# Relative attention: position tables made inside the layernorm, steps split last, blanks in another order

**Profiler page.** One profiled execution on the slowest core, in us unless ns is written; L12 is line 12 of the kernel. 1 busy time (PEld: TensorE's weight loads), 2 busy tenths in 40 slices (PEclk: granted clock), 3 DMA queues, 4 the chain that ended last, 5 costly groups with the idle time before them and its releaser, 6 DMA issues. The chain is left out here.

```text
span 2803.7 us, 64145 instructions
## 1 busy us (share of the span) xinstructions
PE 2424.5 (86%) x25861; PEld 1600.8 (57%) x25861; DVE 2077.3 (74%) x3811; ACT 1585.5 (57%) x4086; POOL 269.5 (10%) x278
## 2 busy tenths in 40 slices
PE   6888888888888888888994999999998887999777
PEld 5666676666666676674442666666642332332376
DVE  6899898899999989892124777788727775886465
ACT  3566666666667666665334777777641113667344
POOL 0000000000000000000011101100003342110342
PEclk9999999999999999999996999999999998999889
DMA  5111111110111111002007998999510003220421
GB/s 188 32 33 25 25 32 33 32 32 18 32 32 33 33 32 32 17 17 72 0 12 198 229 250 227 229 244 236 130 37 2 0 0 108 70 74 20 176 70 65
DMA packets 205727, 219.50 MB, mean 78 GB/s; under 512 B 32966, under 2 KB 191446, under 8 KB 199990
## 3 DMA queue, kind: packets, MB, share of 16 engines
q1 hardware_dynamic: 202400, 209.59, 28.5%
q0 software_dynamic: 2400, 4.95, 0.5%
q10 hardware_dynamic: 633, 0.85, 0.1%
HBM read 137.96 MB, written 79.79 MB: 78 GB/s over the span
## 5 line engine op out<-in xcount | busy, mean ns | idle before, releaser
L3003 DVE TENSOR_REDUCE dl_ZO<-dl_XP 128x64 f32<-128x128 f32 (+6 forms) x448 | 219.7, 491 | 15.4
L2116 ACT ACTIVATE da_AB<-ps 128x384 f32<-128x384 f32 x256 | 124.7, 491 | 137.7 <-PE ps L1963 134.1
L2578 PE MATMUL ps<-dl_ST,ident 128*128 128x512 f32 x416 | 187.8, 595 | 0.0
L2998 DVE TENSOR_TENSOR dl_XP<-dl_ZO,dl_G 128x128 f32<-128x128 f32 (+5 forms) x384 | 177.1, 461 | 13.2
L1596 DVE TENSOR_REDUCE ra_top<-ps 128x1 f32<-128x512 f32 x256 | 159.2, 680 | 36.1 <-PE ps L1362 35.2
L2126 ACT ACTIVATE da_E<-ps,da_top 128x512 f32<-128x512 f32 x256 | 176.2, 688 | 15.3 <-DVE da_top L2273 14.8
L2270 DVE TENSOR_TENSOR ps<-ps,da_window 128x192 f32<-128x192 f32 (+1 forms) x256 | 101.2, 395 | 111.5 <-PE ps L1986 107.2
L2273 DVE TENSOR_REDUCE da_top<-ps 128x1 f32<-128x512 f32 x256 | 177.0, 691 | 8.8
L1496 ACT ACTIVATE ra_PT<-ps 128x512 f32<-128x512 f32 x256 | 136.0, 601 | 61.0 <-PE ps L1393 60.7
L1993 PE MATMUL ps<-ident,da_E 128*128 128x128 f32 x1024 | 168.7, 288 | 1.3 <-ACT da_E L2126 1.3
L2512 PEld LDWEIGHTS ps<-X,dl_taps_v 128*128 128x128 f32 x1088 | 140.3, 210 | 16.6 <-issue 10.9
(11 more groups left out here) (416 smaller groups left out, 5932.2 us busy)
## 6 DMA issues: line engine op xcount, KB each, us to landing
da_bands<-da_AB SPq DMA_DIRECT2D x128, 384.0 KB, 3.8
dl_Abc<-dl_ends SPq DMA_DIRECT2D x64, 512.0 KB, 6.3
da_window<-da_bands SPq DMA_DIRECT2D x128, 192.0 KB, 4.4
da_across<-da_bands SPq DMA_DIRECT2D x128, 192.0 KB, 4.4
da_parts<-da_split SPq DMA_DIRECT2D x64, 96.0 KB, 3.4
ra_parts<-ra_split SPq DMA_DIRECT2D x16, 384.0 KB, 3.7
rf_We<-in_rf_We SPq DMA_DIRECT2D x1, 4608.0 KB, 22.8
da_K<-da_parts SPq DMA_DIRECT2D x16, 256.0 KB
```

The costliest lines, as they stand in the source:

```text
L2116: eng.activation(AB[:, j % STAGES, h, :, :], ps[:, band_bank(v), 0:2 * BAND].rearrange("p (k x) -> p k x", k=2), ACT.Copy)\
L2578: eng.matmul(ps[:, UPDATES[r], :], c.ident[:, :], quarters[:, r, :, :], start=True, stop=alone)
L2998: link(eng.tensor_tensor(XP[:, :, :, SB - t:], seen.unsqueeze(1).to_broadcast([P, 2, I, t + 1]), G[:, x:x + 2, keys][:, ::-1, :].unsqueeze ...
L3003: link(eng.tensor_reduce(ZO[:, to:to + 1 + (2 * I - 1) * CH:CH].rearrange("p (k i) -> p k i", k=2), XP[:, :, :, SB - 1 - t:], AXX, ALU.add))
```

**Old kernel.**

| what | us |
|---|---|
| median of 3 runs | 2801.14 |
| the profiled execution's own time | 2805.52 |
| its span in the trace | 2803.7 |
| TensorE (PE) busy, share of span | 2424.5 (86%) |
| VectorE (DVE) busy | 2077.3 (74%) |
| ScalarE (ACT) busy | 1585.5 (57%) |
| GpSimd (POOL) busy | 269.5 (10%) |
| layernorm ahead of the attention starts | near 1457 |
| attention block starts | near 1471 |
| first band products | 1498.3 |
| first scores | 1519.07 |

**Task.**

```python
rel = jnp.arange(t)[None, :] - jnp.arange(t)[:, None]
rel_pos = jnp.clip(rel + ATT_SPAN, 0, 2 * ATT_SPAN - 1)
p2c_pos = jnp.clip(-rel + ATT_SPAN, 0, 2 * ATT_SPAN - 1)
scores = jnp.einsum('bhqd,bhkd->bhqk', Q, K) * scale
pos_key = (rel_emb @ Wpk.T + bpk).reshape(2 * ATT_SPAN, N_HEADS, D_K)
c2p = jnp.einsum('bhqd,shd->bhqs', Q, pos_key) * scale
c2p = jnp.take_along_axis(c2p, rel_pos[None, None, :, :], axis=-1)
pos_query = (rel_emb @ Wpq.T + bpq).reshape(2 * ATT_SPAN, N_HEADS, D_K)
p2c = jnp.einsum('bhkd,shd->bhks', K, pos_query) * scale
p2c = jnp.swapaxes(jnp.take_along_axis(p2c, p2c_pos[None, None, :, :], axis=-1), -1, -2)
probs = jax.nn.softmax(scores + c2p + p2c, axis=-1)
```

**Patch.** Products and VectorE work for the position tables move from the start of the attention into the layernorm, between its normalisations; TensorE's filler products there change from five to eight, four of them behind the product with `chosen`. Blanks: AT and the second half of the ones move to GpSimd, QU goes from the layernorm to a late place on VectorE, and the zeros of QL go to ScalarE's place behind the eight table packs. `pack_tables` now runs ahead of the blanks of `across`. For every batch, GpSimd splits the steps behind the keys and queries instead of ahead, and their write follows that of the queries.

```diff
 layernorm, TensorE:
+            if tensor_tables:
+                eng.wait_ge(centred, base + B)
+                tensor_tables(eng)
+            else:
                 (the five filler products, as before)
 layernorm, VectorE:
             for b in range(B):
+                if vector_tables:
+                    vector_tables(eng, b)
                 eng.wait_ge(rstd, base + b + 1)
...
+        def relative_tensor_tables(eng):
+            eng.wait_ge(s["loaded"], 16 * len(pairs))
+            eng.matmul(ps[:, 1, 0:P], Wp[:, 0, :], rel[:, 0, :], start=True, stop=True)
+            eng.matmul(ps[:, 1, P:2 * P], Wp[:, 1, :], rel[:, 1, :], start=True, stop=True).then_inc(s["projected"], 1)
+            for _ in range(4):
+                eng.matmul(ps[:, 3, :], c.ones_mean[:, :], c.R[:, 0, :], start=True, stop=True)
+            eng.wait_ge(s["tables"], CHOSEN)
+            eng.matmul(ps[0:HEADS, 2, 0:BAND], chosen[:, :], tables[:, 0, :], start=True, stop=True).then_inc(s["projected"], 1)
+            for _ in range(4):
+                eng.matmul(ps[:, 3, :], c.ones_mean[:, :], c.R[:, 0, :], start=True, stop=True)
+        def relative_vector_tables(eng, b):
+            if b == 0:    (raised, jump zeroed; pkq from the product, settled)
+            elif b == 1:  (chosen, both parts of A_table, ends)
+            elif b == 2:  (both parts of B_table, settled)
...
         def relative_pool_blanks(eng):
             clear(eng, operand(K, ROWS, FIXED), packed_ones)
             clear(eng, operand(K, FIXED, P), 0.0)
             half_ones(eng, 0)
-        def relative_vector_blanks(eng):
-            clear(eng, operand(QU, ROWS, P), 0.0)
+            eng.wait_ge(s["cleared"], 3)
             clear(eng, AT[ROWS:, :, :].rearrange("p h x -> p (h x)"), 0.0)
+            eng.wait_ge(s["cleared"], 4)
+            half_ones(eng, 1)
...
 write_queries(m), SyncE:
-                eng.wait_ge(s["pooled"], POOLED * (b + 1))
+                eng.wait_ge(s["pooled"], POOLED * b + QUERIES_SPLIT)
...
+                if g == 0:
+                    eng.wait_ge(s["pooled"], POOLED * (b + 1))
+                    eng.dma_start(steps[b % 2], step_split[:, :, :]).then_inc(s["written"], 16)
 write_keys(m):
-                eng.wait_ge(s["pooled"], POOLED * b + 6)
+                eng.wait_ge(s["pooled"], POOLED * b + KEYS_SPLIT)
-                if g == 0:
-                    eng.dma_start(steps[b % 2], step_split[:, :, :]).then_inc(s["written"], 16)
...
 ScalarE, pack_tables, behind the eight packs:
+                zeros = c.X[ROWS:FIXED, 0, PAD + T:PAD + T + SPAN].unsqueeze(1).to_broadcast([FIXED - ROWS, GROUPS * QUAD * T // (2 * SPAN), SPAN])
+                eng.activation(operand(QL, ROWS, FIXED).bitcast(F32).rearrange("p (k x) -> p k x", x=SPAN), zeros, ACT.Copy).then_inc(s["cleared"], 1)
                 eng.wait_ge(s["cleared"], CLEARED)
+                eng.wait_ge(s["emptied"], 1)
 ScalarE, start of the attention:
-            (the same zeros, ahead of everything)
             for j in range(SIDES):
                 high(0, j)
             keep_steps(0)
             middle(0, KEYS, 1)
             middle(0, QUERIES, 2)
+            pack_tables()
             (blanks of across)
-            pack_tables()
...
 GpSimd, every batch:
                 less(b, KEYS, 2)
                 less(b, QUERIES, 2)
-                eng.wait_ge(s["cast"], CASTS * b + 3)
-                eng.tensor_tensor(step, step, step_split[:, 0, :], ALU.subtract).then_inc(s["pooled"], 1)
-                eng.wait_ge(s["pooled"], POOLED * b + 3)
-                eng.tensor_copy(step_split[:, 1, :], step).then_inc(s["pooled"], 1)
-                eng.wait_ge(s["pooled"], POOLED * b + 4)
-                eng.tensor_tensor(step_split[:, 2, :], step, step_split[:, 1, :], ALU.subtract).then_inc(s["pooled"], 1)
             def complete(b):
                 last(b, KEYS, 4)
                 last(b, QUERIES, 5)
+                eng.wait_ge(s["cast"], CASTS * b + 3)
+                eng.tensor_tensor(step, step, step_split[:, 0, :], ALU.subtract).then_inc(s["pooled"], 1)
+                eng.wait_ge(s["pooled"], POOLED * b + 5)
+                eng.tensor_copy(step_split[:, 1, :], step).then_inc(s["pooled"], 1)
+                eng.wait_ge(s["pooled"], POOLED * b + 6)
+                eng.tensor_tensor(step_split[:, 2, :], step, step_split[:, 1, :], ALU.subtract).then_inc(s["pooled"], 1)
...
 VectorE, start of the attention: the table operations above are gone; queries(0) and keys(0) come behind raised, fixed and jump; then
             three(tables[:, :, :], lambda i: table_split[:, :, i, :])
             settled()
             three(fixed[:, :], lambda i: fixed_split[:, i, :])
             clear(eng, BT[ROWS:, :, :].rearrange("p h x -> p (h x)"), 0.0)
+            eng.memset(operand(QU, ROWS, P).bitcast(F32), 0.0).then_inc(s["emptied"], 1)
+            eng.memset(V[:, :, :, P:], 0.0).then_inc(s["cleared"], 1)
```

More of the change, by code:

```diff
@@ L40, in __init__ @@
         self.past = self.sem("past")
-        self.pool_blanks = self.vector_blanks = None
+        self.pool_blanks = self.vector_blanks = self.tensor_tables = self.vector_tables = None
     def sb(self, name, shape, ctx=None):
@@ L81, in layernorm @@
     pool_blanks, vector_blanks = c.pool_blanks, c.vector_blanks
-    c.pool_blanks = c.vector_blanks = None
+    tensor_tables, vector_tables = c.tensor_tables, c.vector_tables
+    c.pool_blanks = c.vector_blanks = c.tensor_tables = c.vector_tables = None
     mean, centred, squared, var, log, rstd = (c.ln[n] for n in (
@@ L110, in _ @@
                 variance(b)
[L111 to L114, removed]
+            if tensor_tables:
+                eng.wait_ge(centred, base + B)
+                tensor_tables(eng)
+            else:
+                for b in range(B):
+                    eng.wait_ge(centred, base + b + 1)
+                    eng.matmul(c.ps[:, b, :], c.ones_mean[:, :], c.R[:, b, :], start=True, stop=True)
+                eng.matmul(c.ps[:, 0, :], c.ones_mean[:, :], c.R[:, 0, :], start=True, stop=True)
         @block.vector
@@ L1677, in relative_attention @@
     SIDES = 2
-    SELECTED = 10
-    JUMPED = SELECTED + 3
+    CHOSEN, SELECTED, JUMPED = 6, 11, 13
     TABLED = JUMPED + 4 + 4
-    CLEARED, BLANKED = 9, 2
+    CLEARED, BLANKED = 8, 2
+    QUERIES_SPLIT, KEYS_SPLIT = 4, 3
     CASTS, POOLED, SIDED, PROJECTED = 5, 7, 3, 4
@@ L1685, in relative_attention @@
              "scores", "probs_t", "mixed", "wide_t", "placed", "tables", "sided", "maxima", "probs_v", "inverted",
-             "normed", "added_up", "cast", "ab_copied", "exps", "probs_s", "wide_c", "pooled", "wide", "blanked")
+             "normed", "added_up", "cast", "ab_copied", "exps", "probs_s", "wide_c", "pooled", "wide", "blanked", "emptied")
     s = {n: c.sem("da_" + n) for n in names}
@@ L1735, in relative_pool_blanks @@
             half_ones(eng, 0)
-        def relative_vector_blanks(eng):
-            clear(eng, operand(QU, ROWS, P), 0.0)
+            eng.wait_ge(s["cleared"], 3)
             clear(eng, AT[ROWS:, :, :].rearrange("p h x -> p (h x)"), 0.0)
-        c.pool_blanks, c.vector_blanks = relative_pool_blanks, relative_vector_blanks
-        yield [(s["loaded"], pairs)]
+            eng.wait_ge(s["cleared"], 4)
+            half_ones(eng, 1)
         ends = c.sb("da_ends", [P, 1], ctx)
@@ L1746, in relative_attention @@
         jump = c.sb("da_jump", [2 * HEADS, 1], ctx)
+        ps = c.ps
+        pkq = early[:, 512:768].rearrange("p (k x) -> p k x", k=2)
+        tables = early[:, 768:1152].rearrange("p (k x) -> p k x", k=2)
+        fixed = early[0:HEADS, 2048:2240]
+        A_table, B_table = tables[:, 0, :], tables[:, 1, :]
+        count = [0]
+        def relative_tensor_tables(eng):
[8 more added lines that the diff above has]
+                eng.matmul(ps[:, 3, :], c.ones_mean[:, :], c.R[:, 0, :], start=True, stop=True)
@@ new lines, in relative_vector_tables, with table, settled @@
+        def relative_vector_tables(eng, b):
+            def table(ins):
+                count[0] += 1
+                ins.then_inc(s["tables"], 1)
+            def settled():
+                eng.wait_ge(s["tables"], count[0])
+            pk, pq = pkq[:, 0, :], pkq[:, 1, :]
+            pk_low, pk_up, pq_low, pq_up = pk[:, 0:1], pk[:, P - 1:P], pq[:, P - 1:P], pq[:, 0:1]
+            if b == 0:
+                table(eng.memset(raised[:, :, :, :], 0.0))
+                table(eng.memset(jump[:, :], 0.0))
+                eng.wait_ge(s["loaded"], 16 * len(pairs))
+                eng.wait_ge(s["projected"], 1)
+                table(eng.tensor_tensor(pkq[:, :, :], ps[:, 1, 0:2 * P].rearrange("p (k x) -> p k x", k=2),
+                                        bias[:, PK:PQ + 1].unsqueeze(2).to_broadcast([P, 2, P]), ALU.add))
+                settled()
+            elif b == 1:
+                table(eng.tensor_scalar(chosen[:, :], heads[:, :], pq_low, -scale, ALU.mult, ALU.mult))
```

(28 more changed lines are left out.)

**Estimate beforehand.** TensorE, waiting at boundaries for GpSimd's widening, was taken to set the pace, with ScalarE holding the start: 2801.1 + 8.4 (boundaries) - 1.0 (start) = 2808.5 us, range 2803.5 to 2811.5.

**Outcome.** The edit cost 0.51% of the run time.

| kernel | median us | runs | ratio to before, 95% interval |
|---|---|---|---|
| before | 2801.77 (2798.53 to 2808.31) | 6 | |
| changed | 2817.70 (2809.70 to 2820.41) | 6 | 1.0051 [1.0038, 1.0064] |

The change makes the kernel slower by 0.51%, some 14 us. The profiled execution took 2820.41 us with a span of 2818.6 us, 14.9 us over that of before.

A forecast was written before the change was run, and what follows sets the result against it.

The forecast's parts named there:

- the order pushes the widening back by the split's own 3.05 us: GpSimd at batch boundaries: the step split, put last, starts behind the queries' last part and delays doubling and widening 3.05 us or so.
- the rival by which TensorE makes up the late widening from work in hand: Boundaries: TensorE absorbs the late widening; with the start giving the full 5 us, ends at 2796 us; no separate chance given.
- The cost of a boundary, 2.8 us, three times, plus 8.4 us: Three batch boundaries: TensorE sets the pace, so most of the 3.05 us delay comes through, 2.8 us each, plus 8.4 us.
- the start gives 1.0 us and is held by ScalarE: Attention start: operands packed 4 to 5 us earlier, but ScalarE's zeros and blanks leave its first copy only 1.0 us earlier.
- the eight filler products in the layernorm take back part: Layernorm, TensorE: the eight fillers take back part of what the earlier tables give; no size given.

**Why the prediction was right in direction and too small.**

**The main cause.** Near the end of the first group of each of the first three batches (the batch boundaries) GpSimd has to make the widened inverse sums that TensorE waits for, and the changed kernel puts the split of the steps, 3.0 us of GpSimd, between the last parts of keys and queries, which need ScalarE's casts, and that widening. TensorE's wait goes from 0.99 to 3.99 us, and its granted clock is at the lower level (0.50) when it goes on, which costs another 1.4 to 2.6 us. Three boundaries cost 14.9 us in the trace, the start gives 2.5 us back, and the kernel became 0.51% slower (ratio 1.0051 [1.0038, 1.0064]). With only the split put back first in the changed kernel, for the batches 1 to 3 (counted from 0) that are prepared at the boundaries, the kernel took 2800.17 us against 2800.72 us for the kernel before; with only the split put last in the kernel before, it took 2814.41 us.

**That the order pushes the widening back by the split's own 3.05 us was right.** The prediction saw that the split had filled a time in which GpSimd had to wait for ScalarE's casts anyway, and that TensorE already stood waiting for the widening. Counted from GpSimd's first subtraction of the batch, the last part of the queries ends 7.99 us later in both kernels: where it stood before, the split had cost nothing. The wait grew by 3.00 us at every boundary, so the rival by which TensorE makes up the late widening from work in hand did not come true. That the position ahead of the widening does it, and not the lateness, is shown by the split moved behind the widening: 2801.79 us and a wait of 1.0 us.

**The cost of a boundary, 2.8 us, three times, plus 8.4 us, is the step that failed.** It took the cost of a boundary to be the part of the longer wait that comes through. All 3.0 us come through, and the wait has a second price that the sum left out: granted clock 0.50 to 0.75 in the first microseconds behind it, where it had stayed at 1.00. Measured are 4.89, 4.42 and 5.61 us instead of 2.8, in all 14.9 us instead of 8.4. With filler products on TensorE during the wait, the clock stayed at 1.00 and each of the three boundaries cost 3.0 us and not 4.4 to 5.6; the whole kernel took 2808.94 us, ratio 1.0025 [1.0012, 1.0039]. The Trainium skill, page "TensorE: Matmul & The Clock Gate", section "Part 1: The HAM clock gate", says that the throttled state is the default and that activity releases it; the traces agree, with both levels seen on the same transposes (1.12 us against 0.66 us).

**That the start gives 1.0 us and is held by ScalarE was right in its outcome and incomplete in its path.** The forecast was that ScalarE's zeros and blanks hold its first copy of band products, although the operands come 4 to 5 us earlier. They were issued 4.9 us earlier and were there some 3.2 us earlier, and the copy came 1.3 us earlier. By the trace two paths through ScalarE end within 0.1 us of each other there: its blanks ended near 1498.17 and the copy starts at 1498.08, and TensorE's first band products began only at 1497.52, behind a transfer that ScalarE issues after its 3.70 us of zeros. The prediction named the zeros and blanks as work in front of the copy and not the transfer, and no run took either away. Another 1.2 us are gained between this copy and the next batch. The granted clock averaged 0.80 for 0.78 over the 30 us behind the first scores, which may be a part of it; it was not tried. The total of the start is 2.5 us by the trace, below what the whole time can resolve. That the eight filler products in the layernorm take back part is seen too: the last ones ran to 1472.69, after VectorE had ended its part of the layernorm at 1471.18, and the attention's first product came 15.4 us behind GpSimd's first blank for 14.1 before.

**The sum.** The prediction was 8.4 - 1.0 = 7.4 us. With what was measured it is 14.9 - 2.5 = 12.4 us, and the measured ratio stands for 14 us. The range ended at 2811.5 us, which the clock alone, 5.9 us, was enough to leave. Of the rest some 2 us lie in stretches the change does not touch, and runs of one kernel differ by more than that.

**What to carry to other kernels.**

Before work is moved later on a helper engine, look for what stands behind it in that engine's order and whether the pacing engine already waits for it: a wait of even 1 us says that the helper is on the path, and every microsecond put ahead of it is paid at each repeat. Time in which the helper waits for someone else is free room, and taking work out of it makes that work cost its full length. Where a wait of TensorE grows, price what comes behind it too: here the clock added two thirds as much again (5.9 us to 9.0).

**What the runs showed of the hardware.**

The clock's price varies with the same wait. After 3.99 us of idle the loss behind the wait was 1.9, 1.4 and 2.6 us at the three boundaries, and the kernel before with only the split moved shows nearly the same pair of batch periods (130.34 and 131.61 us against 130.33 and 131.53 us). The loss follows how long the lower level lasted behind the wait: some 4.3, 3.2 and 6.1 us, so that each microsecond at 0.50 cost some 0.44 us (an estimate from these figures). After 0.99 us of idle, and after 0.56 us in the kernel with fillers, the clock stayed at 1.00 and nothing was lost.

A wait need not be as long as 3.99 us. In the kernel before, TensorE idled 2.68 us between the layernorm and the attention; the granted clock was at 0.50 when it went on, and the first two projections took 2.93 us. In the changed kernel the longer row of fillers left 0.30 us of idle there, the clock stayed at 1.00, and the same projections took 1.96 us.

VectorE's small table operations became long where they met GpSimd's blanks in the layernorm. The changed kernel, timeline:

```profile
1466.37 1.52 DVE L1789 TENSOR_SCALAR da_chosen<-da_heads,da_PT 128x16 f32<-128x16 f32 x1
1466.47 1.38 POOL L1734 MEMSET da_AT<- 64x1536 f32 x1
1466.51 1.45 DVE L1790 TENSOR_SCALAR da_PT<-da_PT 128x128 f32<-128x128 f32 x1
```

The first took 0.23 us before, without a blank beside it; now it ends at 1467.89, just when the blank of AT does (1467.85). Two more (1.21 and 1.11 us for 0.25 and 0.28) end at 1469.79 and 1469.85, where the next blank ends at 1469.73. The Trainium skill, page "SBUF — State Buffer", section "Who interferes with whom", says that VectorE and GpSimd hold a shared pair of ports in turn, each for a whole instruction, when VectorE is in one of its two-port modes; these rows agree with that, but no run here took the blank away to show it.
